# A graph layer with gathered and counted edges: 100 units gathered instead of 116, and the gathers issued in fours by TensorE's progress

### What does this kernel compute?

```python
h = x @ node_w.T                                  # 12500 x 64
rf = edge_attr_64 @ review_w.T                    # 400000 x 64
m = (h[src] + rf) * edge_weight1
x = layernorm(x + segment_sum(m, dst, 12500))     # over the 64 features
```

### What does the change do?

The split moves: 100 units are gathered and 1525 tiles counted, in place of 116 and 1269. A round becomes 14 steps with 16 units, so that the loop has 84 steps (six rounds) in place of 70 (seven rounds), and the first group has 13 tiles in place of 9. GpSimd no longer issues a unit's 16 gathers in one go: before each four of them it waits until TensorE has come to a certain point of the round, eight quarters of a unit ahead of an even spread. That point is either the end of a group's x sums, a counted tile, or the turned columns of the next group.

```diff
-UNITS = 116
-STEPS = (2, 1, 2, 1, 2, 2, 1, 2, 1, 2)
+UNITS = 100
+STEPS = (1, 1, 1, 1, 1, 1, 2, 1, 1, 1, 1, 1, 1, 2)
 LATE_UNITS = 4
+QUARTERS = 4
+LEAD = 8
+AT_FIRST = 0.09
+AT_TILE = 0.034
...
-        Unit = namedtuple("Unit", "u i b")
+        Unit = namedtuple("Unit", "u i b r")
...
-            return Unit(r * CYCLE + i, i % CYCLE, r * BATCH + i // BATCH)
+            return Unit(r * CYCLE + i, i % CYCLE, r * BATCH + i // BATCH, r)
...
+            def wait_progress(unit, quarter):
+                steps_ahead, at = divmod(((unit.i * QUARTERS + quarter - LEAD) * ROUND_GROUPS) / (CYCLE * QUARTERS), 1)
+                g = unit.r * ROUND_GROUPS + int(steps_ahead) + 1
+                if isinstance(g, int) and (g < 1 or g >= GROUPS):
+                    return
+                t = int((at - AT_FIRST) / AT_TILE)
+                if at < AT_FIRST:
+                    pool.wait_ge(x_summed, g)
+                elif t < GT:
+                    pool.wait_ge(counted, tiles_before(g) + t + 1)
+                elif not isinstance(g, int) or g + 1 < GROUPS:
+                    pool.wait_ge(turned, g + 2)
...
-                pool.sem_inc(gathers_begun, 1)
                 for t in range(UT):
+                    if t % (UT // QUARTERS) == 0:
+                        wait_progress(unit, t // (UT // QUARTERS))
+                        pool.sem_inc(gathers_begun, 1)
                     k = unit.i % BATCH * UT + t
                     pool.indirect_dma_start(
```

### What did one profiled run look like?

How to read it: one execution, slowest core, us unless ns; L and a number is a source line. 1 busy time by engine, 2 the same in 40 slices (tenths; PEclk the granted TensorE clock), 3 DMA queues, 4 the chain that set the end, 5 groups by cost and what they waited for, 6 DMA issues and landing times.

```text
span 2602.0 us, 74924 instructions
## 1 busy us (share of the span) xinstructions
PE 2459.5 (95%) x28844; PEld 1956.6 (75%) x28845; DVE 1617.7 (62%) x4276; ACT 1212.6 (47%) x1951; POOL 1915.1 (74%) x1885
## 2 busy tenths in 40 slices
PE   2999999999999999999999999999999999999996
PEld 1777776777777777777777777777777777777775
DVE  6666666666666666656666566666566666665665
ACT  0544444444445444445544445544345544444453
POOL 7777777777777767777777777777777777777772
PEclk9999999999999999999999999999999999999998
DMA  7333333333333333333233333333333333333322
GB/s 138 70 71 72 69 64 70 69 69 69 70 64 68 62 77 68 66 72 69 60 69 72 71 62 69 68 72 70 66 67 69 69 63 78 70 62 72 69 59 57
DMA packets 491784, 181.43 MB, mean 70 GB/s; under 512 B 449029, under 2 KB 461508, under 8 KB 491206
## 3 DMA queue, kind: packets, MB, share of 16 engines
q1 hardware_dynamic: 259490, 68.52, 12.4%
q0 software_dynamic: 59392, 60.94, 12.1%
q10 hardware_dynamic: 172510, 46.74, 8.3%
HBM read 172.85 MB, written 3.20 MB: 68 GB/s over the span
## 4 chain that ended last, share of the span: by engine, by line
PE 93%; ACT 2%; DVE 2%; issue 2%; DMA 1%; SPq 0%; DVEq 0%; POOL 0%; POOLq 0%; ACTq 0%
PE count_ps L1235 46%; PE x_sums_ps L1260 30%; PE unit_ps L1166 5%; PE turn_ps L1177 4%; PE attr_ps L1227 4%; ACT counts L1048 2%; PE x_sums_ps L1268 1%; PE turn_ps L1215 1%; PE turn_ps L1212 1%; DMA counts<-dst 1%; PE x_sums_ps L1269 1%; DVE sums L888 0%; PE attr_ps L1150 0%; PE count_ps L1289 0%; DVE x_tab L811 0%
## 5 line engine op out<-in xcount | busy, mean ns | idle before, releaser
L490 POOL DMA_INDIRECT rows<-x,src_cols x1856 | 1905.4, 1027 | 639.1 <-issue 557.3
L1235 PE MATMUL count_ps<-hot_key,hot_lo 128*128 128x343 bf16 x7614 | 1278.9, 312 | 0.0
L1048 ACT ACTIVATE counts<-count_ps 128x686 f32<-128x686 f32 x1269 | 1018.6, 803 | 384.1 <-PE count_ps L1235 365.4
L1235 PEld LDWEIGHTS count_ps<-hot_key,hot_lo 128*128 128x128 bf16 x7614 | 696.5, 101 | 398.0 <-issue 114.4
L1260 PE MATMUL x_sums_ps<-counts,x_tab 128*64 128x126 f32 (+1 forms) x13916 | 788.5, 271 | 48.4 <-ACT counts L1048 47.7
L746 DVE TENSOR_SCALAR hot_key<-count,cols 128x686 bf16<-128x686 f16 x1269 | 540.5, 426 | 455.3 <-PE count_ps L1235 424.8
L1260 PEld LDWEIGHTS x_sums_ps<-counts,x_tab 128*64 128x64 f32 x13916 | 755.0, 137 | 64.2 <-ACT counts L1048 60.1
L747 DVE SCALAR_TENSOR_TENSOR hot_lo<-count,cols 128x384 bf16<-128x384 f16 x1269 | 770.6, 607 | 0.0
L1227 PEld LDWEIGHTS attr_ps<-hot_rel,g_attr 128*128 128x128 f32 x1270 | 210.4, 192 | 36.7 <-issue 14.2
L1227 PE MATMUL attr_ps<-hot_rel,g_attr 128*128 128x14 f32 x1270 | 193.8, 227 | 5.3 <-issue 3.4
L1066 ACT ACTIVATE x_sums<-x_sums_ps 128x126 f32<-128x126 f32 (+1 forms) x71 | 19.6, 276 | 366.0 <-PE x_sums_ps L1260 366.0
(11 more groups left out here) (136 smaller groups left out, 957.7 us busy)
## 6 DMA issues: line engine op xcount, KB each, us to landing
rows<-edge_attr SPq DMA_DIRECT2D x116, 512.0 KB
g_attr<-edge_attr ACTq DMA_DIRECT2D x70, 576.0 KB
rows<-x,src_cols POOLq DMA_INDIRECT x1856
out<-x_tab SPq DMA_DIRECT2D x10, 256.0 KB
g_idx<-src ACTq DMA_DIRECT2D x70, 9.0 KB
g_idx<-dst ACTq DMA_DIRECT2D x70, 9.0 KB
g_w<-edge_weight ACTq DMA_DIRECT2D x70, 9.0 KB
stage<-src SPq DMA_DIRECT2D x29, 32.0 KB
```

Of the source, the lines that this page charges most:

```text
L490: pool.indirect_dma_start(out=rows[:, s, t, 0:F], out_offset=None, in_=x, in_offset=bass.IndirectOffsetOnAxis(ap=src_cols[:, c, k:k + 1].b ...
L1048: act.activation(counts[:, :, t * SPAN:(t + 1) * SPAN].rearrange("p (a h) d -> p a h d", a=2), count_ps[t % 2][:, :, 0:HALF].rearrange("p ...
L1235: last = pe.matmul(count_ps[b][:, a, 0:HALF], hot_lo[h][:, i, :], hot_key[h][:, a * HALF:(a + 1) * HALF], start=(i == 0), stop=(i == 2))
```

### What were the times without the change?

| | before |
|---|---|
| median of 3 runs | 2601.6 us (2601.4 to 2602.2) |
| profiled execution, its own time | 2603.77 us |
| its span | 2602.0 us |
| TensorE matmul busy | 2459.5 us (95%) |
| VectorE busy | 1617.7 us (62%) |
| ScalarE busy | 1212.6 us (47%) |
| GpSimd busy | 1915.1 us (74%) |
| mean busy share of the DMA engines in most slices | 0.3 |
| mean granted TensorE clock | 0.989 |

### What did the forecast say?

The prediction took TensorE's work per step to bound the kernel. To 2601.6 us it added 408 us (402 for the steps, 6 for the first group), giving 3010; with clock dips likeliest 3012 us, 8 in 10 from 2990 to 3035.

### Faster or slower?

Run time went up by 15.5%.

The changed kernel takes 3006.7 us (2998.35 to 3009.92, 8 runs) against 2601.8 us for the kernel before (2599.42 to 2602.52): ratio 1.1555, interval 1.1542 to 1.1567. It is slower by 405 us.

What follows compares the result with a forecast made beforehand.

Steps and rivals of the forecast that it cites:

- The step of the sum: TensorE's loop: 70 steps at 34.73 us, 2431 us, become 84 at 33.73 us, 2833 us: 402 us more.
- The beginning: Start of the kernel: the first group grows from 9 to 13 tiles, at most 1.74 us each, say 6 us more.
- the sum of 408 us: Whole kernel: 402 us more in the loop's steps and 6 us for the larger first group.
- the forecast of 3012 us: Whole kernel: likeliest time 3012 us, 8 in 10 from 2990 to 3035; slower 0.98.
- the dips of the clock: TensorE's loop: a little time added for dips over 14 more steps, between the summed 3010 us and the likeliest 3012.
- The gathers give nothing back: GpSimd: 256 fewer gathers at 1.03 us, off the chain; spreading them cannot return much.
- The strongest way to the other side: GpSimd's queue sets the pace at 1.33 us a gather; 256 fewer would end at 2262 us; faster had 0.01.
- Pacing costs TensorE nothing: New waits before a unit's gathers: its 16 gathers take under a step, so TensorE was expected not to wait.

### Why was the prediction right?

**The outcome and its main cause.** The time rose by 405 us because the change moves 16 units, 32,768 edges, from gathering to counting, and TensorE, which was 95% busy and sets the time, pays for a counted edge about 13 times what it pays for a gathered one. By the rows of the trace before, a gathered unit of 2,048 edges costs TensorE 1.99 us, or 2.19 us with its quarter of a turned batch of indices. A step of the loop counts 18 tiles of 128 edges and takes 31.23 us without units, so 16 tiles with the edges of a unit cost 16 x 31.23 / 18 = 27.8 us. TensorE's busy time rose by 402.9 us. With the new split alone, and no pacing, the kernel took 3002.0 us, 400 us above the kernel before. With half the x sums (TensorE's product of the table x with the counts) left out of the changed kernel, 439 us of TensorE's work by the rows, the kernel took 2562.5 us, 444 us less; the work of the other engines was the same. Both say that TensorE's work is the time here.

**The step of the sum, 70 steps at 34.73 us against 84 at 33.73 us: right.** A step with two units lasted 35.22 us in the changed kernel and one with one unit and a batch 34.00 us, to 0.01 us what the rows of before give. From the first x sums of the loop to the last, the traces have 2529.32 - 69.47 = 2459.9 us before and 2929.19 - 63.63 = 2865.6 us after, 405.7 us more, where the sum had 402. The lines of before, and then of after (start us, duration us):

```profile
69.47 3.10 PE L1260 MATMUL x_sums_ps<-counts,x_tab 128*64 128x63 f32 x98 [0.99 <-ACT counts L1048]
2529.32 10.76 PE L1260 MATMUL x_sums_ps<-counts,x_tab 128*64 128x126 f32 x196 [0.67 <-ACT counts L1048]
```

```profile
63.63 4.10 PE L1282 MATMUL x_sums_ps<-counts,x_tab 128*64 128x91 f32 x98 [0.98 <-ACT counts L1070]
2929.19 10.76 PE L1282 MATMUL x_sums_ps<-counts,x_tab 128*64 128x126 f32 x196 [0.67 <-ACT counts L1070]
```

The sum lacked a term, which hardly shows in the difference: where TensorE's loop jumps back to its start, the step is longer by 5.8 to 7.2 us before (5 jumps, 32.7 us in all) and by 8.2 to 9.0 us after (4 jumps, 34.4 us); a pause of TensorE and a stretch of slow clock, told of below, lie in it.

**The beginning: missed.** The prediction gave the start 6 us more, for a first group of 13 tiles in place of 9. In the traces the first x sums start 5.8 us earlier instead. The chain of the start begins with the load of the destinations, which took 18.48 us before and 8.38 us after: 10 us back that the prediction did not have, while the rest of the start became about 4 us longer. With 1.9 us more behind the last x sums, the traces differ by 405.7 - 5.8 + 1.9 = 401.8 us, as their spans do; the medians differ by 405 us (the profiled executions took 2603.8 and 3005.6 us). So the sum of 408 us had the start about 12 us too high, and the loop and the end about 6 us too low. That the forecast of 3012 us came within 6 us of the measured time is partly luck, because the two misses partly cancel; that the time rises by some 400 us, and why, is not. Nor do the dips of the clock come with the number of steps, as the forecast had it: those in the loop follow its jumps back, one fewer than before.

**The gathers give nothing back: right.** The strongest way to the other side was that GpSimd's queue sets the pace at 1.33 us a gather, which would have ended at 2262 us. It did not: the 256 gathers fewer took GpSimd from 74% to 55% of the span, and it was not on the chain before or after. But the kernel before was close to a balance of the two engines. With half of TensorE's x sums left out of it, it took 2532.3 us instead of the roughly 2235 us that TensorE's work alone would give (2601.8 less 71 x 5.16), its chain was 72% GpSimd, and TensorE waited 211.5 us for gathers. The price of 1.33 us a gather was therefore real (1.34 us there); what was wrong with that case is only that TensorE's limit lay above the queue's by some 70 us. With the changed split that limit falls further behind: 1600 gathers at 1.33 us are 2128 us.

**Pacing costs TensorE nothing: right for this split, as far as it could be resolved, but not in general.** The new waits hold GpSimd's gathers back until TensorE has come to a set point; the prediction expected TensorE never to wait for them. With 100 units the kernel took 3006.7 us with the waits and 3002.0 us without, intervals that overlap, and the view of waits shows no wait of TensorE for a gather. With 116 units the same waits cost 0.32% (2610.2 us, interval of the ratio 1.0021 to 1.0044): one wait of 10.6 us for the gathers of the last unit.

### What carries over to other kernels?

Where work can go to either of two engines, price one unit of it on both, from the rows, before moving the split: here 27.8 us against 2.0 us on TensorE, and 16 x 1.33 = 21 us of GpSimd's queue. By such prices the split is best where both engines finish together; no run here tried more than 116 gathered units. How full the second engine is should be read from the pace of its queue as well as from its busy time: GpSimd's 74% was about 95% with the 0.30 us between gathers counted. Holding back an engine that has hardly any slack can cost where its last piece is wanted, as the 10.6 us at the end show.

### What did the runs show that was not expected?

**A pause and a slower clock where the loop jumps back.** TensorE stops for some microseconds at the first unit sum of most rounds and then runs at half its clock for a while. The changed kernel in stretches of 3 us (stretch, length, TensorE busy us, granted clock, DMA share, GB/s), and its timeline there:

```profile
543.00:546.00 3.00, 2.34 (x42) 1.00 0.13 30
546.00:549.00 3.00, 0.62 (x10) 1.00 0.15 33
549.00:552.00 3.00, 1.23 (x22) 0.73 0.18 33
552.00:555.00 3.00, 3.00 (x17) 0.50 0.47 109
555.00:558.00 3.00, 3.00 (x16) 0.63 0.34 71
558.00:561.00 3.00, 3.00 (x22) 1.00 0.01 3
```

```profile
548.01 0.62 PE L1188 MATMUL unit_ps<-rows,unit_hot 128*32 128x128 f32 x10 [2.67 <-issue]
550.77 1.50 PE L1188 MATMUL unit_ps<-rows,unit_hot 128*32 128x128 f32 x22 [2.15 <-issue]
553.50 3.60 PE L1257 MATMUL count_ps<-hot_key,hot_lo 128*128 128x343 bf16 x12
557.18 1.95 PE L1257 MATMUL count_ps<-hot_key,hot_lo 128*128 128x343 bf16 x12
```

TensorE idled 2.67 and 2.15 us for nothing that the profile shows; then the clock was at 0.50, the 1.2 GHz level, and two tiles took 3.60 us in place of 1.95. The kernel before has one pause of 2.75 us and the same fall at 782 us of its trace. The pauses are as many as the jumps: TensorE's loop runs 5 rounds in the changed kernel and 6 in the kernel before, with the last round written out behind it, and the traces have pauses at 4 and at 5 turns of a round. The last round, which is entered without a jump, starts without one:

```profile
2463.76 5.59 PE L1282 MATMUL x_sums_ps<-counts,x_tab 128*64 128x126 f32 x98
2469.28 1.08 PE L1188 MATMUL unit_ps<-rows,unit_hot 128*32 128x128 f32 x32
```

The queues that bring instructions moved 8 packets in the 15 us from 540 us on, around a jump, and 2 in the 15 us from 2464 us on, where the last round begins (packets, MB, share of 16 engines):

```profile
q8 instruction: 4, 0.07, 1.9%
q14 instruction: 4, 0.03, 0.8%
```

```profile
q8 instruction: 2, 0.03, 0.7%
```

**The first load took half the time.** The chain of the start in the kernel before, and in the changed one (start us, duration us):

```profile
4.64 18.48 DMA counts<-dst
```

```profile
4.66 8.38 DMA counts<-dst
```

The pacing with 116 units had 17.00 us there, and the split with 100 units without pacing 8.48 us, so it goes with the split. The load has 116 rows of 8 KB in the one case and 100 in the other. The Trainium skill (DMA: Bandwidth & Descriptors, "Why a DMA increments its semaphore by 16 and not by 1") says that a DMA uses the largest number of engines, up to 16, that divides the slowest dimension of both its sides; by that rule 116 rows would go to 4 engines and 100 to 10. The packets in the traces fit it: of the 8 KB rows of this load 3.5 were under way at once on average before (at most 5) and 8.1 after (at most 13), and in the first 40 us the mean busy share of the DMA engines was 0.77 before and 0.99 after. No run here changed the number of rows alone.
